# The edge loop of a graph network: the second half of the aggregation matmuls is issued ahead of the filter matmuls

## The chip, the cores and the metric

The kernel runs on one core of a Trainium2 chip, with its five engines: TensorE (matmuls), VectorE, ScalarE, GpSimd and SyncE (which issues transfers here). The metric is the device time of one execution in microseconds; the median of several runs counts.

## The reference, cut to what matters

Four layers follow one another: a graph layer, a mixture of experts, an attention over the edges of the graph, and a feed-forward layer on chosen rows. Only the first one is touched. For 50,000 edges between 3,125 nodes of 256 features, sorted by their target:

```python
C = 0.25 * (jnp.cos(e_ji * pi) + 1.0)
W = ssp(e_ji_basis @ fw1.T + fb1) @ fw2.T + fb2        # ssp(x) = softplus(x) - log 2
W = W * C[:, None]
h = x @ w1.T
msg = h[src] * W
agg = jax.ops.segment_sum(msg, dst, num_segments=x.shape[0])
```

## The kernel before, in words

The function `edges_first` does these lines in a loop over 110 groups of four tiles of 128 edges (`IG` = 4). A group has two items (`JG` = 2) of two tiles each, and each item belongs to one window of 128 target nodes. The engines run programs of their own, in the order in which they are written, and meet through semaphores. All of them go through the same steps r, made by `rounds`; `at(k)` is group r + k, so an engine works on several groups in one step, and `real` says whether such a group exists. Eight steps make one turn of the loop; the first and the last ones are written out.

In step r TensorE does the following.
- `add_item(a, 0)` for a = r-1: the first item of that group is added up by target node. A tiny matmul (L579, 2 columns) readies the bank of the other window; then two fp32 matmuls (L582, 256 columns, two weight loads and matmuls each in the profile) multiply the one-hot matrix `hot` of the targets by the messages `msg`, and accumulate in the PSUM bank of the window. It waits for `s_msg` (VectorE has made the messages of group a) and for `s_acc` (ScalarE has copied out what the item before left).
- `z` of group r+5, if it exists: four matmuls of 512 columns (L596, L597), the first layer of the filter.
- `e_w` of group r+1, if it exists: the second layer, in four parts j = 0 to 3 of seven matmuls of 256 columns each (L612 to L616). It waits for `s_hl` and for `s_msg` of group r, as `msg` reads the same single PSUM tile `wp`.
- `add_item(a, 1)`, the second item of group a. Where `e_w` exists it stands between j = 0 and j = 1.

Each `add_item` needs the one before it to have been copied out, since ScalarE's copy (`keep`, L632) reads the bank in which the sum goes on:

```python
need(pe, None, (s_msg, g.n + 1), (s_acc, g.n * JG + j), own=True)
```

The address of the bank depends on the window, which is read from a table at run time; so L579 and L582 carry register arithmetic.

ScalarE's order in a step is: `keep(a, 0)`, the cast `hidh` of group r+3, `keep(a, 1)`, exp and ln of group r+5, the gather's indices and two casts of the edge attributes of group r+7. VectorE's is: the one-hot matrices of group r+1, `hid` of group r+4, the low parts `eaa` and `hidl`, and last `msg` of group r+1 (L697), which waits for the `e_w` of that group and for its gathered rows. GpSimd gathers the rows of `h` (L317), up to eight groups ahead, and SyncE loads the edge attributes.

The stage ahead of this loop, `source_features`, makes `h`; its copy L491 and its matmul L476 occur in the rows below.

Of the kernel before, what the change touches and what calls it, by code (L numbers as in the profile page):

```python
# [282 lines left out]
def real(g):  # L283

    return not isinstance(g.n, int) or 0 <= g.n < g.COUNT

def need(eng, gate, *waits, own=False):

    waits = [(s, n) for s, n in waits if not isinstance(n, int) or n > 0]  # L290
    for s, n in waits:
        eng.wait_ge(s, n)
    if waits and not own:
        eng.sem_inc(gate, 1)

def rounds(eng, step, before, after, kind=Group):

    size = kind.UNROLL
    end = (kind.COUNT - before) // size
    for r in range(-before, size):
        step(lambda ahead: kind(0, r + ahead))
    with eng.Fori(1, end) as it:
        for q in range(size):
            step(lambda ahead: kind(it, q + ahead))
    for r in range(size * end, kind.COUNT + after + 1):
        step(lambda ahead: kind(0, r + ahead))
# [22 lines left out]
def item_windows(eng, c, n):  # L332

    both = eng.value_load(c.g_row[0:1, bass.ds(n, 1)], min_val=0, max_val=2 * (NW - 1))
    return both >> 1, (both + 1) >> 1
# [159 lines left out]
def edges_first(c, A):  # L496
# [7 lines left out]
    with ExitStack() as s:  # L504
# [27 lines left out]
        with nc.Block() as block:  # L532
            @block.sync
            def _(sp):
                def load(at):

                    g = at(9)
                    if not real(g):
                        return
                    tiles = item_values(sp, g, c.t_row, NT - 1)  # L540
                    need(sp, None, (s_el, g.n - 3), own=True)
                    for j in range(JG):
                        sp.dma_start(ea[:, g.slot4, j * TE:(j + 1) * TE], A["eaT"][:, bass.ds(tiles[j] * TE, TE)]).then_inc(s_ea[g.slot4], 16)
                    if isinstance(g.n, int) and g.n == 1:

                        sp.dma_start(c.u_w3[:, :, :], A["g_w3T"].rearrange("(k p) n -> p k n", p=P)).then_inc(s_next, 16)
                        sp.dma_start(c.u_w2[:, :, :], A["g_w2T"].rearrange("(k p) n -> p k n", p=P)).then_inc(s_next, 16)
                        sp.dma_start(c.u_b2[:, :], bcast_rows(A["g_b2"], P)).then_inc(s_next, 16)
                        sp.dma_start(c.u_bias[:, :], bcast_rows(A["g_b3"], P)).then_inc(s_next, 16)
                rounds(sp, load, 9, 0)  # L550
                sp.dma_start(c.m_rw[:, :, :], A["r_wT"].rearrange("(k p) n -> p k n", p=P)).then_inc(s_next, 16)
                sp.wait_ge(s_next, 16 * 5)
# [16 lines left out]
            @block.tensor  # L569
            def _(pe):  # L570
                mm = nc.tensor.matmul
                pe.wait_ge(s_cst, 1)
                pe.wait_ge(s_zero, 3)
                pe.wait_ge(s_none, 1)

                def add_item(g, j, wins):

                    need(pe, None, (s_msg, g.n + 1), (s_acc, g.n * JG + j), own=True)
                    mm(other(wins[j])[:, 0:2], none[:, :], w2h[:, 0, 0:2], start=True, stop=False, skip_group_check=True)  # L579
                    for half in range(CT):  # L580
                        t = j * CT + half
                        last = mm(bank(wins[j]), hot[:, g.slot4, t, :], msg[:, g.slot4, t, :], start=False, stop=False, skip_group_check=True)  # L582
                    last.then_inc(s_agg, 1)

                def step(at):
                    a = at(-1)
                    if real(a):
                        sums = item_windows(pe, c, a.n)
                        add_item(a, 0, sums)
                    g = at(5)  # L590
                    if real(g):

                        need(pe, None, (s_el, g.n + 1), (s_hid, g.n - 1), own=True)
                        for m in range(KC):
                            z, cols = zp[g.slot][:, m * W2:(m + 1) * W2], slice(m * P, (m + 1) * P)
                            mm(z, w1b[:, cols], eab[:, g.slot, :], start=True, stop=False)  # L596
                            last = mm(z, w1a[:, cols], eaa[:, g.slot, :], start=False, stop=True)  # L597
                        last.then_inc(s_z, 1)
                    g = at(1)
                    if real(a) and not real(g):  # L600
                        add_item(a, 1, sums)
                    if real(g):

                        need(pe, None, (s_hl, g.n + 1), (s_msg, g.n), own=True)
                        for j in range(IG):
                            if j == 1 and real(a):
                                add_item(a, 1, sums)
                            w = wp[:, j * D:(j + 1) * D]

                            cols = [slice((k * IG + j) * P, (k * IG + j + 1) * P) for k in range(KC)]  # L610
                            for k in range(KC):
                                mm(w, hidl[:, g.slot, cols[k]], w2h[:, k, :], start=(k == 0), stop=False)  # L612
                                mm(w, hidh[:, g.slot4, cols[k]], w2l[:, k, :], start=False, stop=False)  # L613
                            mm(w, share[:, :], b2hl[:, :], start=False, stop=False)
                            for k in range(KC):
                                last = mm(w, hidh[:, g.slot4, cols[k]], w2h[:, k, :], start=False, stop=(k == KC - 1))  # L616
                        last.then_inc(s_w, 1)
                rounds(pe, step, 5, 1)

            @block.scalar  # L620
# [1788 lines left out]
```

## Time and profile before

| | |
|---|---|
| median of 3 runs | 2299.4 us (2297.0 to 2305.09) |
| the profiled execution's own time | 2305.09 us |
| its span, first to last instruction | 2303.3 us |
| TensorE matmuls busy | 1842.7 us, 80% |
| VectorE busy | 1637.9 us, 71% |
| GpSimd busy | 1146.7 us, 50% |
| ScalarE busy | 1055.2 us, 46% |
| granted TensorE clock, mean (1 is 2.4 GHz) | 0.898 |

The profile comes from one execution. In it PE is a matmul on TensorE, PEld its weight load, DVE VectorE, ACT ScalarE, POOL GpSimd; an engine's name with a q is its queue of register and semaphore instructions. Tiles of `edges_first` have names that begin with `e_`. Matmuls overlap and their ends are modelled, so starts say more than durations. The edge loop takes about the stretch from 85 to 787 us.

### The profile page before, as it was taken

The page shows a single profiled execution, that of the slowest core. Times are in us where ns is not written, and L with a number is a line of the kernel's source. Part 1 is how long each engine was busy: PE and PEld are TensorE (multiplying, and loading weights), DVE is VectorE, ACT ScalarE, POOL GpSimd, SP SyncE. Part 2 cuts the span into 40 slices and gives each one's busy share as a digit, 9 for nine tenths or more (in the row PEclk, how much of TensorE's full clock was granted, in tenths as well). Part 3 has the DMA queues.
Part 4 walks back from the last instruction along what each step waited for, and adds up shares of the span by engine and source line. Part 5 has one row for each costly group of instructions (what it writes and reads, how often), then busy time and mean ns, then how long its engine had stood idle before and what let it go on. Part 6 is the DMA issues. An engine that isn't in the chain of part 4 may idle for free. (4 is left out here: it accounts for less than half of the span.)

```text
span 2303.3 us, 44345 instructions
## 1 busy us (share of the span) xinstructions
PE 1842.7 (80%) x10786; PEld 1606.3 (70%) x10787; DVE 1637.9 (71%) x3035; ACT 1055.2 (46%) x2312; POOL 1146.7 (50%) x1154
## 2 busy tenths in 40 slices
PE   4699999999999897399376877877787787451898
PEld 3599999999999786399365656656565565341898
DVE  4488888888888465255475788788787878587564
ACT  1677777777777353144013444343444443010343
POOL 0476666666666016444264776666666664020200
PEclk8799999999999996599688899899999989675899
DMA  3443333333333122333164665555555554100000
GB/s 98 136 117 108 106 107 107 105 105 109 105 107 99 39 66 77 126 116 113 61 201 152 196 190 159 159 162 156 158 161 148 164 158 116 57 3 20 31 23 23
DMA packets 124320, 255.92 MB, mean 111 GB/s; under 512 B 23428, under 2 KB 68885, under 8 KB 124182
## 3 DMA queue, kind: packets, MB, share of 16 engines
q0 software_dynamic: 61792, 186.60, 28.0%
q1 hardware_dynamic: 61974, 66.65, 9.5%
q10 hardware_dynamic: 416, 1.18, 0.2%
q8 instruction: 43, 0.70, 0.1%
q14 instruction: 95, 0.78, 0.1%
HBM read 221.93 MB, written 34.24 MB: 111 GB/s over the span
## 5 line engine op out<-in xcount | busy, mean ns | idle before, releaser
L1876 POOL DMA_INDIRECT a_rows<-kv_table,a_idx x440 | 467.0, 1061 | 254.6 <-issue 124.8
L317 POOL DMA_INDIRECT e_rows<-h_table,e_idx x440 | 455.7, 1036 | 212.8 <-issue 106.9
L1951 PE MATMUL a_q<-q,a_spread 128*128 x880 | 250.3, 433 | 79.8 <-ACT a_spread L1927 69.0
L1951 PEld LDWEIGHTS a_q<-q,a_spread 128*128 128x128 f32 x880 | 176.5, 211 | 121.9 <-issue 98.0
L1960 PE MATMUL a_agg<-a_rows,x 128*128 128x264 f32 x880 | 240.9, 421 | 24.6 <-DVE a_rows L2017 23.6
L612 PE MATMUL e_w<-w2h,e_hidl 128*128 128x256 f32 x880 | 247.8, 304 | 2.9 <-DVE e_msg L697 2.9
L582 PE MATMUL e_agg<-e_msg,e_hot 128*128 128x256 f32 x880 | 244.2, 400 | 0.0
L1960 PEld LDWEIGHTS a_agg<-a_rows,x 128*128 128x128 f32 x880 | 180.7, 210 | 73.6 <-issue 22.1
L613 PE MATMUL e_w<-w2l,e_hidh 128*128 128x256 f32 x880 | 226.6, 280 | 0.0
L697 DVE TENSOR_TENSOR e_msg<-e_w,e_rows 128x1024 f32<-128x1024 f32 x110 | 134.7, 1224 | 93.7 <-PE e_w L616 92.9
L1927 ACT COPY a_spread<-a_hotT 128x512 f32<-128x512 f32 x110 | 64.5, 586 | 258.0 <-PE a_hotT L1975 257.9
L612 PEld LDWEIGHTS e_w<-w2h,e_hidl 128*128 128x128 f32 x880 | 166.3, 189 | 14.2 <-issue 5.1
L616 PE MATMUL e_w<-w2h,e_hidh 128*128 128x256 f32 x880 | 175.4, 281 | 0.0
L2011 DVE TENSOR_TENSOR sums<-sums,a_agg 128x264 f32 x220 | 94.3, 429 | 109.8 <-issue 45.7
L613 PEld LDWEIGHTS e_w<-w2l,e_hidh 128*128 128x128 f32 x880 | 166.2, 189 | 6.3
L632 ACT COPY sums<-e_agg x220 | 80.9, 368 | 169.9 <-PE e_agg L582 169.9
L582 PEld LDWEIGHTS e_agg<-e_msg,e_hot 128*128 128x128 f32 x880 | 149.9, 190 | 11.5
L2030 DVE TENSOR_TENSOR a_rows<-a_q,a_rows 128x1024 f32<-128x1024 f32 x110 | 133.8, 1216 | 23.3 <-PE a_q L1951 12.8
L1895 ACT ACTIVATE a_apart<-iota_n,dst_rel 128x128 f32<-128x128 f32 x440 | 140.5, 392 | 0.6 <-issue 0.3
L2051 DVE TENSOR_REDUCE a_sc<-a_rows 128x32 f32<-128x1024 f32 x110 | 133.6, 1214 | 8.2
L667 DVE TENSOR_TENSOR e_hidl<-e_hid,e_hidh 128x1024 fp32r<-128x1024 f32 x110 | 135.0, 1227 | 3.3
L684 DVE SCALAR_TENSOR_TENSOR e_hid<-e_soft,e_z 128x1024 f32<-128x1024 f32 x110 | 133.0, 1209 | 5.1 <-ACT e_soft L652 5.1
(419 smaller groups left out, 4574.2 us busy)
## 6 DMA issues: line engine op xcount, KB each, us to landing
e_ea<-in_eaT SPq DMA_DIRECT2D x220, 64.0 KB
m_rows<-expert_rows SPq DMA_DIRECT2D x32, 272.0 KB, 2.7
e_rows<-h_table,e_idx POOLq DMA_INDIRECT x440
a_rows<-kv_table,a_idx POOLq DMA_INDIRECT x440, 3.7
q_ab<-expert_out SPq DMA_DIRECT2D x50, 128.0 KB, 3.3
kv_table<-q_kv SPq DMA_DIRECT2D x25, 256.0 KB, 2.1
u_stage<-in_m_w SPq DMA_DIRECT2D x16, 256.0 KB
x<-in_x SPq DMA_DIRECT2D x1, 3200.0 KB, 13.6
```

The costliest lines, as they stand in the source:

```text
L317: c.nc.gpsimd.indirect_dma_start(out=rows[:, g.slot8, j, :], out_offset=None, in_=table, in_offset=bass.IndirectOffsetOnAxis(ap=idx[:, g.s ...
L582: last = mm(bank(wins[j]), hot[:, g.slot4, t, :], msg[:, g.slot4, t, :], start=False, stop=False, skip_group_check=True)
L612: mm(w, hidl[:, g.slot, cols[k]], w2h[:, k, :], start=(k == 0), stop=False)
L613: mm(w, hidh[:, g.slot4, cols[k]], w2l[:, k, :], start=False, stop=False)
L616: last = mm(w, hidh[:, g.slot4, cols[k]], w2h[:, k, :], start=False, stop=(k == KC - 1))
L667: low = lambda to, x, h: v.tensor_tensor(to, x, h.bitcast(F32), ALU.subtract)
L697: v.tensor_tensor(msg[:, g.slot4, :, :], wp[:, :].rearrange("p (a d) -> p a d", a=IG), rows[:, g.slot8, :, :], ALU.mult).then_inc(s_msg, 1)
L1876: nc.gpsimd.indirect_dma_start(out=rows[:, g.slot * IG + j, 0:2 * D], out_offset=None, in_=c.kv_dram, in_offset=bass.IndirectOffsetOnAxis( ...
L1895: nc.scalar.activation(apart[:, j, :], c.iota_n[:, :], ACT.Abs, bias=c.dst_rel[:, bass.ds(g.n * IG + j, 1)], scale=-1.0).then_inc(s_ap, 1)
L1951: last = mm(qp[g.pair][:, j * D:(j + 1) * D], spread[:, g.pair, j, :], window(c.q, wins[j // CT]), start=True, stop=True)
L1960: last = mm(ap[j][:, 0:DM], hot[:, t, :], rows[:, t, D:ROW], start=(half == 0), stop=(half == CT - 1))
L2030: v.tensor_tensor(keys, qp[i.pair][:, :].rearrange("p (a d) -> p a d", a=IG), keys, ALU.mult).then_inc(s_pr, 1)
```

## The change

In TensorE's step, `add_item(a, 1)` is issued right behind the matmuls of `z`, ahead of `e_w`'s wait and of all its four parts. It stood behind part j = 0 (where `e_w` exists). Where no `e_w` exists its place is as it was.

```diff
                         last.then_inc(s_z, 1)
+                    if real(a):
+                        add_item(a, 1, sums)
                     g = at(1)
-                    if real(a) and not real(g):
-                        add_item(a, 1, sums)
                     if real(g):
 
                         need(pe, None, (s_hl, g.n + 1), (s_msg, g.n), own=True)
                         for j in range(IG):
-                            if j == 1 and real(a):
-                                add_item(a, 1, sums)
                             w = wp[:, j * D:(j + 1) * D]
```

## Rows read from the trace of the kernel before

**Rows 1.** The page's first part: busy time, share of the span, instructions.
```profile
PE 1842.7 (80%) x10786; PEld 1606.3 (70%) x10787; DVE 1637.9 (71%) x3035; ACT 1055.2 (46%) x2312; POOL 1146.7 (50%) x1154
```

**Rows 2.** Stretches: length, busy PE, PEld, DVE, ACT, POOL; clock, DMA share, GB/s.
```profile
400.00:500.00 100.00, 100.00 (x685) 93.77 (x685) 86.58 (x130) 76.17 (x130) 67.64 (x65) 1.00 0.36 106
...
770.00:780.00 10.00, 8.74 (x63) 7.76 (x61) 3.50 (x6) 1.17 (x4) 0.00 (x0) 1.00 0.00 0
...
1300.00:1400.00 100.00, 77.53 (x358) 60.14 (x358) 84.55 (x148) 43.84 (x133) 73.84 (x71) 0.98 0.65 184
```

**Rows 3.** Waits, 100 to 700 us: us in total, times, longest us.
```profile
ACT sums L632 <- PE e_agg L582: 129.6, 96, 1.8
...
PE e_w L612 <- DVE e_msg L697: 0.6, 1, 0.6
```

**Rows 4.** Timeline of one step: start us, us, engine, line, operation; idle before.
```profile
402.28 0.16 PE L579 MATMUL e_agg<-w2h,e_none 128*128 128x2 f32 x1
...
402.70 1.23 DVE L697 TENSOR_TENSOR e_msg<-e_w,e_rows 128x1024 f32<-128x1024 f32 x1 [0.85 <-PE e_w L616]
...
403.72 0.40 PE L596 MATMUL e_z<-e_eab,w1b 128*128 128x512 f32 x1
...
403.89 0.36 ACT L632 COPY sums<-e_agg  x1
403.95 0.39 PE L597 MATMUL e_z<-e_eaa,w1a 128*128 128x512 f32 x1
403.98 0.19 PEld L612 LDWEIGHTS e_w<-w2h,e_hidl 128*128 128x128 f32 x1
...
404.19 0.28 PE L612 MATMUL e_w<-w2h,e_hidl 128*128 128x256 f32 x1
...
405.01 0.17 PE L579 MATMUL e_agg<-w2h,e_none 128*128 128x2 f32 x1
405.01 0.73 PEld L582 LDWEIGHTS e_agg<-e_msg,e_hot 128*128 128x128 f32 x4
...
406.54 0.37 ACT L632 COPY sums<-e_agg  x1 [1.34 <-PE e_agg L582]
...
408.45 0.16 PE L579 MATMUL e_agg<-w2h,e_none 128*128 128x2 f32 x1
```

**Rows 5.** Timeline of the first step without `z`, r = 105.
```profile
753.96 0.16 PE L579 MATMUL e_agg<-w2h,e_none 128*128 128x2 f32 x1
...
755.46 0.37 ACT L632 COPY sums<-e_agg  x1 [0.93 <-PE e_agg L582]
...
755.67 0.36 PE L612 MATMUL e_w<-w2h,e_hidl 128*128 128x256 f32 x1 [0.57 <-DVE e_msg L697]
```

**Rows 6.** Timeline: a step without `z`, then the first one without `e_w`.
```profile
772.12 0.16 PE L579 MATMUL e_agg<-w2h,e_none 128*128 128x2 f32 x1
...
778.18 0.16 PE L579 MATMUL e_agg<-w2h,e_none 128*128 128x2 f32 x1
...
779.95 0.37 ACT L632 COPY sums<-e_agg  x1 [3.31 <-PE e_agg L582]
780.78 0.19 PEld L579 LDWEIGHTS e_agg<-w2h,e_none 128*128 128x128 f32 x1 [1.88 <-issue]
...
781.00 0.73 PEld L582 LDWEIGHTS e_agg<-e_msg,e_hot 128*128 128x128 f32 x4
```

**Rows 7.** Line L579, 760 to 800 us: count, ns min/median/max, starts.
```profile
L579 PEldq FUSED_REGOPS  x18: 46/64/79, 762.0 to 785.8; - x18
```

**Rows 8.** Timeline of the stage before: a weight load behind a ScalarE copy.
```profile
55.68 0.37 ACT L491 COPY n_h<-n_hp 128x256 f32 x1 [0.53 <-PE n_hp L476]
...
56.16 0.73 PEld L476 LDWEIGHTS n_hp<-n_w,n_xT 128*128 128x128 f32 x4 [0.70 <-issue]
```

**Rows 9.** Timeline of TensorE at the lower clock, first `e_w` matmuls.
```profile
102.21 0.41 PE L612 MATMUL e_w<-w2h,e_hidl 128*128 128x256 f32 x1
102.42 0.41 PE L613 MATMUL e_w<-w2l,e_hidh 128*128 128x256 f32 x1
```

## The prediction, made before the changed kernel ran

> **What bounds the kernel now.** I read four views. The page's first part [rows 1] says that TensorE is the busiest engine, 80% of the span. The chain that ended last covers only 7% of the span in its engines, at the very end, so it says nothing of this change. The stretches [rows 2] show the edge loop: between 400 and 500 us TensorE is busy for 100.00 of 100 us at a granted clock of 1.00 (2.4 GHz), VectorE for 86.58 and ScalarE for 76.17. The reader is to see that TensorE sets the pace there. The waits [rows 3] agree: from 100 to 700 us VectorE's product `msg` held up TensorE's `e_w` matmul once, for 0.6 us, while ScalarE's copy out of `e_agg` waited 129.6 us for TensorE. The timeline of one step [rows 4] then gives the positions of everything that the change moves.
>
> One step runs from the first `add_item` to the next one: 402.28 to 408.45, so 6.17 us [rows 4]. I count time within a step from the start of that first L579 matmul, at 0. TensorE does `add_item(a, 0)`; the four matmuls of `z`; the seven of j = 0 (from 1.91, 404.19); `add_item(a, 1)` at 2.73 (405.01); and the other 21, until 6.17. There is a loop beside it: `msg` starts at 0.42 (402.70) and is 1.23 long, so it ends at 1.65; the L612 weight load that waited for it starts at 1.70 (403.98). The matmul follows its L597 predecessor by 0.24 us (403.95 to 404.19), against 0.23 us between two matmuls of `z` (403.72 to 403.95), so this wait ends in time, but only just.
>
> **The change, part by part.** No instruction is added or removed. In steps r = 1 to 108 (110 groups; `a` = r-1 and group r+1 both exist) `add_item(a, 1)` moves ahead of the wait for `msg` and ahead of the seven matmuls of j = 0. Its matmuls, its two orders of transition (fp32 to fp32r and back) and all the rest cost what they did. What moves is two waits.
>
> *The wait that gains cover.* The `msg` wait of L604 now has a further `add_item` in front of it. In steps with `z` it cost nothing, so nothing comes back: at most 0.02 us a step, the 0.24 against 0.23 with its rounding, and I take 0. In the four steps without `z` (r = 105 to 108) it costs 0.57 us [rows 5]; that is 2.3 us in all, and it is spent again below.
>
> *The wait that loses cover.* `add_item(a, 1)` needs `s_acc` at 2a + 1: ScalarE must have copied the bank that `add_item(a, 0)` filled. Now z and j = 0 lie between the two. After the change only z does, and TensorE, with z done, would start L579 at 1.91. When is the copy done?
> - ScalarE starts the copy 1.61 us after `add_item(a, 0)` in the steady loop (402.28 to 403.89) [rows 4], because its own casts are still running. Where it was idle it took 1.50 us (753.96 to 755.46) [rows 5]. After the change it will be idle: its second copy starts 1.53 us after the L582 weight load (405.01 to 406.54), which I put at 2.55 below, so at 4.08; from the second copy to the first of the next step it needs 6.17 - 2.65 = 3.52 us of its own work or waiting, so it is free at 7.60; the step will be 6.81 long, and 7.60 - 6.81 = 0.79 is ahead of 1.50. I take 1.50.
> - The copy is 0.37 us long [rows 4]. It ends at 1.87.
> - From its end to TensorE's L579 weight load: the trace has this very wait, in the tail of the loop, where the second `add_item` follows the first with nothing between. The copy there ends at 779.95 + 0.37 = 780.32 and the weight load starts at 780.78: 0.46 us [rows 6]. Part of that is the address arithmetic that L579 carries, behind the wait in program order: register operations of 46 to 79 ns, two for each `add_item` [rows 7]. A wait on a ScalarE copy without such arithmetic takes 0.11 us (55.68 + 0.37 = 56.05, weight load at 56.16) [rows 8]. That is the lower bound, 0.46 the nearest row; I take 0.46, since the moved lines keep their arithmetic behind the wait. The load starts at 2.33.
> - From this load to that of the first L582, with an empty pipe: 0.22 us (780.78 to 781.00) [rows 6]. That one starts at 2.55.
> - From there the old step tells the rest: L582's load to the next step's L579 is 3.44 us with 21 matmuls (405.01 to 408.45), and the seven of j = 0 add 0.82 (404.19 to 405.01) [rows 4]: 4.26.
>
> The new step is 2.55 + 4.26 = 6.81 us, against 6.17: 0.64 us more. This holds where z exists, r = 1 to 104: 104 x 0.64 = 66.6 us. In the four steps without z the new step is 6.81 too, for the copy and not z sets its start, against 6.06 (772.12 to 778.18) [rows 6]: 4 x 0.75 = 3.0 us. Sum: 69.6 us.
>
> The Trainium skill ("TensorE: Matmul & The Clock Gate", section "Step-by-step: what each phase is for") says that TensorE may pull a weight load ahead of matmuls in flight. The weights of L579 never change, so by that rule the load could be done before the copy ends, and the step would cost about 0.42 instead of 0.64 us more, some 46 us. The tail row speaks against it: there the load begins only after the copy.
>
> **What is queued behind the new wait.** On TensorE the two L582 matmuls, the whole of `e_w` (28 matmuls) and so `msg`; VectorE waits for that, with 13 us of idle in 100 already. ScalarE's second copy, and exp and ln behind it, come 0.18 us earlier in the step (4.08 instead of 406.54 - 402.28 = 4.26), and none is late. GpSimd's gathers follow `msg` of seven groups before and get more room. So the whole stall lands in the step: nothing else is as late, and nothing behind the loop overlaps with it.
>
> **Against which time.** The profiled execution spans 2303.3 us and took 2305.1; by it the changed kernel takes 2374.7. The median of the three runs is 2299.4, 5.7 less, so I forecast 2299.4 + 69.6 = 2369.0 us.
>
> **Rivals.**
> - *The address work is done before the wait, or the signal is as quick as in the first stage.* Then 0.11 us stands for 0.46: the load starts at 1.98 and the stall is 0.29 us. 104 x 0.29 + 4 x 0.40 = 31.8 us: 2331. For it: the 0.11 us itself [rows 8]. Against it: the tail shows the same wait of the same line [rows 6].
> - *The stall is longer.* ScalarE may still be as late as now (1.61), which gives 0.75 us a step and 81 us, or need the 1.77 us of 778.18 to 779.95 [rows 6], which gives 0.91 and 98 us: 2380 to 2398. Against it: the 0.7 us to spare worked out above.
> - *The short idle brings the clock down.* At 1.2 GHz an `e_w` matmul comes every 0.21 us instead of 0.12 [rows 9], so at least 28 x 0.09 = 2.5 us a step. Were a fifth of the steps to run so, 21 x 2.5 = 53 us would come on top: 2422. Against it: in the tail of the loop, with a gap of 0.57 us in each step and TensorE busy 8.74 of 10 us, the clock stayed 1.00, and from 1300 to 1400 us it was 0.98 at 77.53 of 100 [rows 2]. The same page of the Trainium skill (section "A second HAM failure mode: psum-queue depth-cycling") tells of a kernel in which frequent short idling between groups of matmuls made the clock swing; by that rule this rival would be the likely one, and the stretches do not bear it out [rows 2].
> - *No change.* The copy would have to be signalled by 1.80 or so instead of 2.33; or the order of the work would not really differ on the engine. The rows give no room for it: the copy alone ends at 1.87. 2299.
> - *Faster.* The loop through `msg` (matmuls to product to matmuls) may be what paces the step, hidden in TensorE's overlapping records, since its wait ends just at the deadline. A whole `add_item`, 0.98 us, would then cover it. It decides only if `msg` were late by more than the new wait costs. The largest lateness seen is 0.57 us in four steps and 0.02 elsewhere: 2.3 + 2.1 = 4.4 us back, 2295. Even that would need the new wait to be free.
>
> **How the numbers follow.** I give my forecast 0.75, the quick signal 0.09, the longer stall 0.07, the clock 0.03, no change 0.03, faster 0.03. About 7 us either way (0.3%) is what a measurement of this kernel tells from no change. All cases but the last two are slower: 0.94; within 0.3%: 0.04; faster: 0.02, as most of the last case's 4.4 us lies within the 0.3%. The forecast's own range is 2355 to 2380. The range that is to hold 8 in 10 takes in the nearer bounds of the unknown costs, the quick signal at 2331 and the copy as late as now at 2380: 2330 to 2384.
>
> **What the profile of the changed kernel would show.** If right: TensorE's L579 has an idle time in nearly every step, ended by ScalarE's copy, some 108 times; L579 to L579 of the first `add_item` is 6.8 us; the first copy starts 1.50 us behind it and the waiting weight load 0.46 us behind the copy's end; L612 waits for `msg` nowhere, in the steps without z either; TensorE's busy share of the loop falls below 100 in 100 us and the clock stays 1.00; all behind the loop is as long as before and about 70 us later. A gap of 0.1 instead of 0.46 us would show the second case, a copy at 1.6 or later the third, a clock under 1.00 between 200 and 700 us the fourth. I am wrong altogether if the copy of the first half is signalled before z ends.

## The result, and the profile after

The changed kernel is slower, as forecast, by somewhat less than the sum: 2356.01 us (median of 4 runs, 2353.37 to 2360.2) against 2298.2 us. The ratio is 1.0247, with a 95% interval of 1.0221 to 1.0273, so about 57 us more (51 to 63). The forecast was 69.6 us more, 2369.0 us. Lines below the edit have moved up by two: `keep`'s copy, L632 before, is L630, and `e_w`'s L612 to L616 are L610 to L614. The kernel before ran again beside each later group of kernels, and ratios there are against those runs: 2294.47 us (17 runs) for the two with early addresses in the changed order, the one behind the third matmul and the one ahead of `z`, 2298.12 us (27 runs) for the rest; one of the 17, at 3772.75 us, was in a slow state and is in no ratio.

One step of the changed kernel, in the timeline (the same stretch of time as in [rows 4]):

```profile
401.48 0.17 PE L579 MATMUL e_agg<-w2h,e_none 128*128 128x2 f32 x1
...
402.98 0.37 ACT L630 COPY sums<-e_agg  x1 [0.64 <-PE e_agg L582]
403.15 0.40 PE L597 MATMUL e_z<-e_eaa,w1a 128*128 128x512 f32 x1
...
403.75 0.19 PEld L579 LDWEIGHTS e_agg<-w2h,e_none 128*128 128x128 f32 x1 [0.63 <-issue]
...
403.96 0.73 PEld L582 LDWEIGHTS e_agg<-e_msg,e_hot 128*128 128x128 f32 x4
...
405.49 0.37 ACT L630 COPY sums<-e_agg  x1 [1.19 <-PE e_agg L582]
...
408.22 0.17 PE L579 MATMUL e_agg<-w2h,e_none 128*128 128x2 f32 x1
```

The reader is to see the chain that the step now hangs on. The first `add_item` begins at 401.48; the copy begins 1.50 us later and ends at 403.35; the last matmul of `z` began at 403.15, and with the 0.23 us of a `z` matmul [rows 4] TensorE could have gone on at 403.38 with its load hidden. Instead the weight load of the second `add_item` begins at 403.75, 0.40 us behind the end of the copy. The step is 408.22 - 401.48 = 6.74 us long; it was 6.17. Most steps are a little better than this one: the median distance from copy to load is 0.36 us and the median step 6.72.

Line L579 over the whole loop, the kernel before first (count, ns min/median/max, first and last start):

```profile
L579 PE MATMUL e_agg<-w2h,e_none x220: 164/167/266, 112.1 to 785.9; 128*128 128x2 f32 x110
its engine sat idle before it (us, times) until:
  issue: 5.1, 3
  ACT sums L632: 3.9, 3
```

and the changed one:

```profile
L579 PE MATMUL e_agg<-w2h,e_none x220: 164/266/267, 112.0 to 846.9; 128*128 128x2 f32 x110
its engine sat idle before it (us, times) until:
  issue: 95.4, 215
  ACT sums L630: 9.0, 7
```

From the first to the last L579 the loop took 673.8 us before (112.1 to 785.9) and takes 734.9 us now (112.0 to 846.9): 61.1 us more over 108 steps, 0.57 us each. Two things are worth learning from these rows. The idle time is counted for weight loads and matmuls alike, so it is more than was lost. And it is put down to "issue", not to ScalarE: the semaphore rose before the register instructions that stand between the wait and the load, so when the load began, the last thing that it had waited for was its own queue. Who reads only the names does not find the copy here; the timeline shows it.

Waits of the changed kernel, 100 to 700 us (us, times, longest), and the stretch that answers to [rows 2]:

```profile
ACT sums L630 <- PE e_agg L582: 158.7, 175, 1.6
...
DVE e_msg L695 <- PE e_w L614: 117.3, 88, 1.5
...
PEld e_agg L579 <- issue: 54.3, 88, 0.7
```

```profile
400.00:500.00 100.00, 97.30 (x624) 85.85 (x624) 79.06 (x120) 71.15 (x121) 58.40 (x60) 1.00 0.33 98
```

ScalarE waits for TensorE in front of both copies of a step (175 times, against 96 [rows 3]), so it has time to spare; TensorE does 624 matmuls in 100 us instead of 685; the clock is still 1.00.

### The profile page after: what moved, and what is told of

The parts are those of the page before. It is cut to its first block and busy times, and to the rows that moved or that the text cites. A ratio compares the mean times of both kernels' runs of the same rounds, so it can differ in the third digit from the quotient of the medians.

```text
span 2355.7 us, 44345 instructions
## 1 busy us (share of the span) xinstructions
PE 1868.0 (79%) x10786; PEld 1594.1 (68%) x10787; DVE 1640.0 (70%) x3035; ACT 1064.7 (45%) x2312; POOL 1127.1 (48%) x1154
## 5 line engine op out<-in xcount | busy, mean ns | idle before, releaser
L317 POOL DMA_INDIRECT e_rows<-h_table,e_idx x440 | 431.6, 981 | 292.3 <-ACT e_idx L324 183.4
L1949 PE MATMUL a_q<-q,a_spread 128*128 x880 | 245.2, 427 | 80.3 <-ACT a_spread L1925 72.9
L1949 PEld LDWEIGHTS a_q<-q,a_spread 128*128 128x128 f32 x880 | 174.2, 208 | 121.6 <-issue 98.6
L610 PE MATMUL e_w<-w2h,e_hidl 128*128 128x256 f32 x880 | 247.1, 303 | 0.6 <-DVE e_msg L695 0.6
L582 PE MATMUL e_agg<-e_msg,e_hot 128*128 128x256 f32 x880 | 246.0, 402 | 0.1
L630 ACT COPY sums<-e_agg x220 | 82.0, 373 | 221.1 <-PE e_agg L582 221.1
L614 PE MATMUL e_w<-w2h,e_hidh 128*128 128x256 f32 x880 | 175.1, 280 | 0.0
L610 PEld LDWEIGHTS e_w<-w2h,e_hidl 128*128 128x128 f32 x880 | 166.2, 189 | 3.9 <-issue 1.0
L582 PEld LDWEIGHTS e_agg<-e_msg,e_hot 128*128 128x128 f32 x880 | 149.5, 190 | 15.5
```

The costliest lines, as they stand in the source:

```text
L317: c.nc.gpsimd.indirect_dma_start(out=rows[:, g.slot8, j, :], out_offset=None, in_=table, in_offset=bass.IndirectOffsetOnAxis(ap=idx[:, g.s ...
L1949: last = mm(qp[g.pair][:, j * D:(j + 1) * D], spread[:, g.pair, j, :], window(c.q, wins[j // CT]), start=True, stop=True)
```

## The experiments

Two theories were set against each other. The copy theory is that of the prediction: the step waits for ScalarE's copy of the first half. The order theory says that the place between `z` and `e_w` costs by itself, through other transitions of TensorE or a sequencer that comes late.

**Addresses ahead of the wait, on TensorE.** The edit to the changed kernel:

```diff
                 def add_item(g, j, wins):
 
+                    pe.lower_ap(other(wins[j])[:, 0:2])
+                    pe.lower_ap(bank(wins[j]))
                     need(pe, None, (s_msg, g.n + 1), (s_acc, g.n * JG + j), own=True)
```

> The changed order, with one more edit: TensorE computes the addresses of both banks ahead of the waits of add_item, not behind them. Copy theory (the step waits for ScalarE's copy, and 0.39 us pass from its end to the weight load, mostly address arithmetic): the load follows the copy by 0.05 to 0.11 us, the stall falls from 0.55 to about 0.26 us a step, the step is 6.43 us, the time about 2298 + 28 = 2326 us. Order theory (the place between z and e_w costs by itself, through transitions or a late sequencer): nothing changes, 2356 us.

Measured: 2307.95 us, ratio to the kernel before 1.0062 (1.0042 to 1.0083), so 14 us more and not 28. The timeline, where L581 and L584 are what L579 and L582 were:

```profile
403.74 0.17 PE L581 MATMUL e_agg<-w2h,e_none 128*128 128x2 f32 x1
...
405.24 0.37 ACT L632 COPY sums<-e_agg  x1 [0.64 <-PE e_agg L584]
...
405.67 0.19 PEld L581 LDWEIGHTS e_agg<-w2h,e_none 128*128 128x128 f32 x1 [0.30 <-ACT sums L632]
...
405.78 0.73 PEld L584 LDWEIGHTS e_agg<-e_msg,e_hot 128*128 128x128 f32 x4
...
410.04 0.17 PE L581 MATMUL e_agg<-w2h,e_none 128*128 128x2 f32 x1
```

The load now follows the end of the copy (405.61) by 0.06 us instead of 0.40, and its idle time is put down to ScalarE at last. The second gap shrank too, from 0.21 to 0.11 us (405.67 to 405.78). The prediction had called these 0.22 us an empty pipe; half of them was the address arithmetic of L582. That is what the expectation lacked. The step is 6.30 us (403.74 to 410.04): 1.50 + 0.37 + 0.06 + 0.11 + 4.26.

**Addresses ahead of the waits, on TensorE and ScalarE.** The same two lines ahead of `keep`'s wait as well:

```diff
                 def keep(a, j, wins):
 
+                    act.lower_ap(flat(c.sums[:, bass.ds(wins[j], 1), 0:D]))
+                    act.lower_ap(bank(wins[j]))
                     need(act, s_ag, (s_agg, a.n * JG + j + 1))
```

> The changed order, with the addresses computed ahead of the waits on TensorE and on ScalarE (for its copy) too. Copy theory: the copy starts about 1.27 us into the step instead of 1.50, ends at 1.64, and the load could start at 1.73, ahead of the 1.79 at which z lets it: the stall is gone, the step is 6.17 us, the time that of the kernel before within 3 us, 2298 us. Order theory: still 2356 us.

Measured: 2295.03 us against 2294.47 us of the kernel before, ratio 1.0005 (0.9993 to 1.0017).

```profile
403.94 0.17 PE L581 MATMUL e_agg<-w2h,e_none 128*128 128x2 f32 x1
...
405.20 0.37 ACT L634 COPY sums<-e_agg  x1 [0.68 <-PE e_agg L584]
...
405.62 0.40 PE L599 MATMUL e_z<-e_eaa,w1a 128*128 128x512 f32 x1
405.63 0.19 PEld L581 LDWEIGHTS e_agg<-w2h,e_none 128*128 128x128 f32 x1
405.86 0.17 PE L581 MATMUL e_agg<-w2h,e_none 128*128 128x2 f32 x1
...
410.12 0.17 PE L581 MATMUL e_agg<-w2h,e_none 128*128 128x2 f32 x1
```

The copy starts 1.26 us into the step, not 1.50, and ends at 405.57; the load goes under the last `z` matmul without idle time. The step is 6.18 us. The order of the matmuls is still the changed one, and the whole cost is gone.

The early addresses could in principle save time of their own and so hide a cost of the order. The kernel before with the same lines, measured further below, answers that. Its `add_item` matmuls, under those of this kernel:

```profile
L581 PE MATMUL e_agg<-w2h,e_none x220: 165/165/271, 113.8 to 785.7; 128*128 128x2 f32 x110
```

```profile
L581 PE MATMUL e_agg<-w2h,e_none x220: 164/167/242, 112.5 to 783.6; 128*128 128x2 f32 x110
```

With early addresses the loop takes 671.9 us in the changed order and 671.1 in the old one, against 673.8 in the kernel before. This decides against the order theory: once the copy comes in time, the place costs no more than about 1 us in 108 steps.

**The second `add_item` behind the third matmul of j = 0, and behind the fifth.** The first of the two edits, in the loop over k of the kernel before (the second puts the call behind the L614 matmul, under `if j == 0 and real(a)`):

```diff
                                 mm(w, hidl[:, g.slot, cols[k]], w2h[:, k, :], start=(k == 0), stop=False)
+                                if j == 0 and k == 1 and real(a):
+                                    add_item(a, 1, sums)
                                 mm(w, hidh[:, g.slot4, cols[k]], w2l[:, k, :], start=False, stop=False)
```

> add_item(a, 1) stands behind the third of the seven matmuls of part j = 0. Copy theory: these three give 0.35 us more cover; the load must wait until 2.27 instead of starting at 2.14, and with the emptied pipe (0.1) the step loses 0.23 us: 24 us in all, 2322 us. Order theory: it stands between matmuls of e_w as it did in the kernel before, so 2298 us.

> add_item(a, 1) stands behind the fifth of the seven matmuls of part j = 0. Copy theory: its load may start at 1.79 + 5 x 0.117 = 2.37 us, behind the 2.27 at which the copy lets it, so nothing is lost: 6.17 us a step, the time of the kernel before within 3 us. Order theory: 2298 us too; with the runs at zero and three matmuls this places the bend.

Measured behind the third: 2318.45 us, ratio 1.0112 (1.0093 to 1.013), 26 us more, where 24 were expected. Behind the fifth: 2300.52 us, ratio 1.0008 (0.9987 to 1.003), no difference that can be told.

```profile
405.44 0.16 PE L579 MATMUL e_agg<-w2h,e_none 128*128 128x2 f32 x1
...
406.94 0.37 ACT L632 COPY sums<-e_agg  x1 [0.28 <-issue]
407.67 0.19 PEld L579 LDWEIGHTS e_agg<-w2h,e_none 128*128 128x128 f32 x1
```

This is the third-matmul kernel: with seven matmuls ahead of the second `add_item` in all (four of `z`, three of `e_w`), the load comes 2.23 us into the step, as it did behind `z` alone (403.75 - 401.48 = 2.27). It is set by the copy, which ends at 407.31, and not by what stands ahead. With nine matmuls ahead it is not:

```profile
403.68 0.19 PEld L579 LDWEIGHTS e_agg<-w2h,e_none 128*128 128x128 f32 x1
403.80 0.17 PE L579 MATMUL e_agg<-w2h,e_none 128*128 128x2 f32 x1
...
405.30 0.37 ACT L632 COPY sums<-e_agg  x1
406.17 0.19 PEld L579 LDWEIGHTS e_agg<-w2h,e_none 128*128 128x128 f32 x1
```

Here it comes at 2.37, the place that the matmuls ahead give it. Behind `z` alone that place is 1.79 us: 1.91, where `e_w` began [rows 4], less the 0.12 by which a hidden load precedes its matmul (403.68 to 403.80 in this kernel). Five matmuls of 0.117 us come on top. The bend lies between the two, as the copy theory has it.

**Both `add_item`s ahead of `z`.** In TensorE's step of the changed kernel:

```diff
                         add_item(a, 0, sums)
+                        add_item(a, 1, sums)
...
-                    if real(a):
-                        add_item(a, 1, sums)
```

> Both add_items stand ahead of z, so nothing but the wait lies between them. Copy theory: z no longer covers the copy and comes on top: the second load at 2.27, L582's at 2.48, z 0.94, e_w and the rest 4.25: 7.65 us a step, about 155 us over the kernel before, 2455 us. Order theory: one fp32 block less to go in and out of, at most 2356 us.

Measured, a single run: 2455.81 us. In its timeline, where the copy is L629, the first L579 of a step is at 404.03 and the next at 411.67, 7.64 us:

```profile
404.03 0.16 PE L579 MATMUL e_agg<-w2h,e_none 128*128 128x2 f32 x1
...
405.53 0.37 ACT L629 COPY sums<-e_agg  x1 [1.17 <-PE e_agg L582]
406.26 0.19 PEld L579 LDWEIGHTS e_agg<-w2h,e_none 128*128 128x128 f32 x1 [1.50 <-issue]
...
411.67 0.16 PE L579 MATMUL e_agg<-w2h,e_none 128*128 128x2 f32 x1
```

The load again comes 2.23 us into the step, now with nothing in between. Zero, four and seven matmuls of cover end at the same place.

**The kernel before, once more.** No edit.

> The kernel before, unchanged, profiled a second time, for the 8 us between the sum of the prediction and the measured change. If the stages behind the edge loop vary between executions, the attention stage (756 us in the first profile, 750 in that of the changed kernel) comes out shorter here, near 750, with the edge loop at 6.17 us a step as before. If the change itself made that stage shorter, it is 756 again.

Its loop has the step of before. The matmuls of the attention stage, in the first profile of the kernel before and then in this one:

```profile
L1951 PE MATMUL a_q<-q,a_spread x880: 379/379/792, 1244.8 to 1945.6; 128*128 x176
```

```profile
L1951 PE MATMUL a_q<-q,a_spread x880: 379/379/791, 1243.7 to 1935.7; 128*128 x176
```

700.8 us the first time and 692.0 the second, for the same program, so it took 9 us less without any change; 693.9 in the changed kernel (1305.5 to 1999.4, there L1949). The second profile was taken later, and not surely on the same chip, so what makes the difference is open. The two first profiles differ by 52.4 us in their spans (2355.7 against 2303.3) while the loop alone grew by 61.1; 6.9 of the missing 8.7 us are these matmuls (700.8 - 693.9). Against the span of this second profile, 2293.8 us, the changed kernel has 61.9 us more.

**Addresses ahead of the waits in the kernel before, and in its attention stage.** The order of the kernel before, with the lines of the first two experiments, and these two places in the attention stage, the second in the second run only:

```diff
                         wins = item_windows(pe, c, g.n)
+                        for w in wins:
+                            pe.lower_ap(window(c.q, w))
                         need(pe, None, (s_sp, g.n + 1), (s_pr, g.n - 1), own=True)
...
                         wins = item_windows(dve, c, a.n)
+                        for w in wins:
+                            dve.lower_ap(window(c.sums, w))
                         for j in range(JG):
```

> The kernel before, its order kept, with addresses computed ahead of the waits in the edge loop (TensorE, ScalarE) and for the a_q matmuls of the attention stage (TensorE). There 0.14 us of register work stand between the end of the wait and the weight load, once for each of 110 groups. If this wait is on the path of the attention loop: up to 110 x 0.14 = 15 us less, 2280 us, besides 1 to 2 us in the last steps of the edge loop. If VectorE sets the pace there (84.55 of 100 us busy): within 3 us of the kernel before.

> As the run before, and VectorE too computes the addresses of the two windows of sums ahead of its waits in the attention stage. If its idle time ahead of these additions (109.8 us, 45.7 of it issue) is on the path: another 5 to 15 us less. If it only trades places with the wait for TensorE: no difference to the run before.

Measured: the first 2295.36 us, ratio 0.9986 (0.9964 to 1.0007), not to be told from the kernel before. The second 2283.06 us, ratio 0.9946 (0.9927 to 0.9965): 8 to 17 us faster, and so ahead of both kernels of this case. The two differ only in VectorE's lines, so the 12.3 us between their medians go with these lines. VectorE's lines without TensorE's were not tried, and that VectorE sets the pace there was only argued. Where the time comes from is not shown either. VectorE's idle time in front of an addition to the sums that is put down to the addition before it is 21.6 us (74 times) in the first kernel and 1.3 us (6 times) in the second. But the stage's matmuls took 702.7 us in the first profile and 689.4 in the second, and 689.7 in the kernel of the second experiment, whose attention stage has no edit.

## Why the prediction was right, and where its sum was off

- *TensorE bounds the loop, and the two moved waits are what changes.* Right. The `msg` wait gave nothing back in steps with `z`.
- *The copy starts at 1.50, ScalarE being idle by then.* Right: 1.50 (401.48 to 402.98), and ScalarE waits in front of it.
- *The copy ends at 1.87.* Right (403.35).
- *0.46 us from the copy to the load.* This term of the sum was too large for the loop itself. There, in the 96 steps r = 8 to 103, the distance is 0.36 or 0.37 us 86 times and 0.39 or 0.40 ten times, as in the step shown. In the twelve steps that are written out, r = 1 to 7 and 104 to 108, it is 0.46 to 0.57. Step r = 105:

```profile
811.71 0.17 PE L579 MATMUL e_agg<-w2h,e_none 128*128 128x2 f32 x1
...
813.21 0.37 ACT L630 COPY sums<-e_agg  x1 [1.74 <-PE e_agg L582]
...
814.04 0.19 PEld L579 LDWEIGHTS e_agg<-w2h,e_none 128*128 128x128 f32 x1 [1.59 <-issue]
```

  Here it is 0.46 us to the hundredth (813.58 to 814.04), and the step is the forecast 6.81 us. The row of the prediction came from the written-out part and was right for it, and it was carried over to the 96 steps of the loop. Over them the 0.09 us or so too much make about 9 us, as much as the 8.5 by which the sum, 69.6, stands above the 61.1 measured. In the written-out part the wait is an instruction by itself, a semaphore event of 51 ns ahead of the address arithmetic:

```profile
L292 PEldq EVENT_SEMAPHORE  x3: 51/51/51, 780.4 to 785.5; - x3
```

  This is line L292 of the kernel before from 778 to 786 us, three of them for three such waits. In the step shown of the changed kernel no such event stands between the copy and the load, only two register operations and one ALU operation; that one of these carries the wait is inferred. The choice between 0.11 and 0.46 was right in kind: the distance was mostly the arithmetic, as its removal showed (0.36 to 0.40 became 0.04 to 0.06 in the loop, 0.46 became 0.12 in most written-out steps).
- *0.22 us from that load to the next, for an empty pipe.* Right in size (0.21), wrong in cause: half of it was address arithmetic too (0.11 without).
- *4.26 us for the rest.* Right (403.96 to 408.22).
- *Nothing behind the loop changes.* No effect of the change shows there. The attention stage's own variation hid 7 us of the loop's 61 in the first pair of profiles, which the prediction had not allowed for; the medians, with about 57 us (51 to 63), agree with the loop's 61.
- *The signs.* The idle time in front of L579 came, but it was put down to "issue" and not to ScalarE's copy as forecast. `e_w` waits for `msg` in none of the steps without `z` any more, as forecast; it did so four times before.

Of the rivals, the quick signal (2331 us) failed on the 0.36 to 0.40 us; its condition, arithmetic ahead of the wait, was then made true, and gave even less than its price because it took both pieces of arithmetic away. The longer stall failed since the copy was not late. No change and faster failed as the prediction had it: the copy ends behind the 1.79 us at which `z` would let the load go, and `msg` set no pace: in the second experiment it has its added cover and no stall is left, and the step is no shorter than before. The clock stayed at 1.00 with TensorE busy for 97.30 of 100 us: the rule of the Trainium skill on frequent short idling ("TensorE: Matmul & The Clock Gate", section "A second HAM failure mode: psum-queue depth-cycling") did not show in this loop, though the weight loads stood idle for about 0.6 us ahead of the second L579 in each step of the loop. The weight load that never changes was not pulled ahead either, as the tail row had said; the same page's rule on loads pulled ahead (section "Step-by-step: what each phase is for") has them overtake matmuls in flight. In the changed kernel and in those behind the third matmul and ahead of `z`, the load began only 0.35 us or more after the end of the copy that it waited for, and the cost was 57 us and not the 46 of that rule.

## What to carry to other kernels

Count for each wait the time from the work that raises it to the work that it holds, and compare it with what stands between the two in the order of issue: here about 2.25 us were needed, `z` gave 1.79, and each further `e_w` matmul gave 0.117. When a matmul or copy has an address that is computed at run time, look at where its register arithmetic is emitted: behind the wait it lengthens each handover (by 0.30 to 0.34 us for L579, 0.10 more for L582, and 0.24 us on ScalarE here), ahead of it it cost nothing that these runs could tell. A wait that the profile calls "issue" may still be a dependency, with registers in between.

## What the runs showed of the hardware that was not expected

Address arithmetic of one matmul, two fused register operations and one ALU operation, lengthened the way from the end of the copy to the weight load by 0.34 us in the steps shown (0.40 with it, 0.06 without) and by 0.30 in most others. That is about 0.1 us an instruction, while their durations, 46 and 72 ns and 36 ns in the step shown, add up to 0.15 us. Without it TensorE's weight load began 0.04 to 0.06 us after ScalarE's copy had ended. The same wait, written out in front of the loop and behind it, took about 0.1 us longer with the arithmetic (0.46) and 0.06 us longer without (0.12). The attention stage of an unchanged program differed by 9 us between two executions (700.8 and 692.0 us), while the edge loop's step stayed at 6.17 us in both.
